# Layer 0 of a two-layer kernel rewritten: one projection of q and k with halves exchanged by transfers, scores in 64-row halves, wide attention-value groups

### Which function is being tuned?

```python
def _apply_rope(x, cos, sin):
    x1, x2 = jnp.split(x, 2, axis=-1)
    rot = jnp.concatenate([-x2, x1], axis=-1)
    return x * cos + rot * sin
...
q = (x @ Wq.T).reshape(b, s, NH, HD).transpose(0, 2, 1, 3)
k = (x @ Wk.T).reshape(b, s, NKV, HD).transpose(0, 2, 1, 3)
v = (x @ Wv.T).reshape(b, s, NKV, HD).transpose(0, 2, 1, 3)
q = _apply_rope(q, cos, sin)
k = _apply_rope(k, cos, sin)
k = jnp.repeat(k, GROUPS, axis=1)
v = jnp.repeat(v, GROUPS, axis=1)
...
scores = jnp.einsum('bhtd,bhsd->bhts', qi, ki) * mask
...
out = out.transpose(0, 2, 1, 3).reshape(b, s, NH * HD)
return out @ Wo.T
...
bw1 = _binarize(w1)
h = jnp.einsum('bsd,hd->bsh', x, bw1) + b1
h = jax.nn.gelu(h, approximate=False)
bw2 = _binarize(w2)
out = jnp.einsum('bsh,dh->bsd', h, bw2) + b2
```

### What was edited?

q is projected once per pair, two pairs to a bank; ScalarE copies it to SBUF, four transfers write it with its 32-row halves exchanged, GpSimd multiplies that by the sines, VectorE the bank by the cosines and adds. k is treated so too, with half the projections. Scores are made in six sets per element, each of three F32R terms, each term as two products of 64 rows (the two key heads of a unit), 512 columns wide, into two banks of a four-bank pair. Six masks of 128x1024 follow; the attention-value groups are four, each over two pairs. The first FFN product takes the signs of w1 as one exact F32R part (two terms) and ScalarE's gelu scales by alpha. Both layer norms' scaled rows are made by ScalarE, the residual additions by GpSimd, and the mean square for the last norm is worked out from the variance. The lists of all engines are reordered. The diff, cut to its core:

```diff
-                step(v.tensor_tensor(ta[:], ta[:], tb[:], ALU.subtract))
-                for c in range(HB):
-                    a = alpha[:, c:c + 1] if m == 0 else alpha[:, HB:HB + 1]
-                    q = slice(c * P, (c + 1) * P)
-                    step(v.scalar_tensor_tensor(tb[:, q], ta[:, q], a, src[:, q], ALU.mult, ALU.subtract))
-                v.tensor_tensor(bw[:, m, :], tb[:], src, ALU.add).then_inc(s_bw, 1)
+                if m == 0:
+                    v.tensor_tensor(bw[:, 0, :], ta[:], tb[:], ALU.subtract).then_inc(s_bw, 1)
+                else:
+                    step(v.tensor_tensor(ta[:], ta[:], tb[:], ALU.subtract))
+                    step(v.scalar_tensor_tensor(tb[:], ta[:], alpha[:, HB:HB + 1], src, ALU.mult, ALU.subtract))
+                    v.tensor_tensor(bw[:, 1, :], tb[:], src, ALU.add).then_inc(s_bw, 1)
...
+        ksb, kr, kf = sb("k_plain", [P, UNITS, S]), sb("k_turned", [P, UNITS, S]), sb("k_rope", [P, UNITS, S])
+        kkh, kkl = ([sb(f"k_rope_{n}{i}", [P, UNITS, S], F32R) for i in range(2)] for n in ("high", "low"))
         vv = [sb(f"v_rows{i}", [P, TPS, NKV * HD]) for i in range(2)]
         gh = [sb(f"gelu_h{i}", [P, HB, S]) for i in range(2)]
-        oT = [sb(f"attn_outT{i}", [P, PAIRS, S]) for i in range(2)]
-        qd = [sb(f"q_twice{i}", [P, 2, S]) for i in range(2)]
-        qs = [sb(f"q_stack{i}", [P, 2, S]) for i in range(2)]
-        qh, ql = ([sb(f"q_stack_{n}{i}", [P, 2, S], F32R) for i in range(4)] for n in ("high", "low"))
-        pp = [sb(f"probs{i}", [P, 2 * SCW]) for i in range(2)]
-        bank_q = psum("bank_q")
-        bank_s = [psum(f"bank_s{i}") for i in range(2)]
-        bank_av = [psum(f"bank_av{i}") for i in range(2)]
-        m0, m1, bank_o = psum("bank_m0"), psum("bank_m1"), psum("bank_out")
+        oT = sb("attn_outT", [P, PAIRS, S])
+        qsb, qr, qf = ([sb(f"q_{n}{i}", [P, 2, S]) for i in range(2)] for n in ("plain", "turned", "rope"))
+        qh, ql = (sb(f"q_rope_{n}", [P, PAIRS, S], F32R) for n in ("high", "low"))
+        pp = [sb(f"probs{i}", [P, 2, 512]) for i in range(SETS)]
+        bank_s = [psum(f"bank_s{i}", (P, 2, 512)) for i in range(2)]
+        bank_g = [psum(f"bank_mixed{i}") for i in range(2)]
+        bank_av, bank_o = psum("bank_av"), psum("bank_out")
         s_zero, s_zeroed = sem("s_zero_ready"), sem("s_slots_zeroed")
...
+            def turn(to, plain, signal):
+                for at in range(0, P, HD // 2):
+                    other = at ^ (HD // 2)
+                    sp.dma_start(to[at:at + HD // 2], plain[other:other + HD // 2]).then_inc(signal, 16)
+            def turn_q(h, b):
+                wait_apart(sp, (s_zero, 1), (qe_ready, 4 * b + h + 1), (q_ready, 4 * b + h - 1))
+                turn(qr[h % 2], qsb[h % 2], q_turned[h])
...
         @block.gpsimd
...
+            def sines(h, b):
+                pool.wait_ge(q_turned[h], 64 * b + 64)
+                g.tensor_tensor(qr[h % 2][:], qr[h % 2][:], over2(rope_s), ALU.mult).then_inc(qs_ready, 1)
+            def lower(h, b):
+                pool.wait_ge(qh_ready, 4 * b + h + 1)
+                half = slice(2 * h, 2 * h + 2)
+                g.tensor_tensor(ql[:, half, :], qf[h % 2][:], qh[:, half, :].bitcast(F32), ALU.subtract).then_inc(ql_ready, 1)
...
+                    norm(0, b + 1, pl1, rs1)
+                if cur:
+                    lower(2, b)
+                if prev:
+                    rows = x1[:, bass.ds(2 * b - 2, 2), :]
+                    wait_apart(pool, (s_c, 1), (xn_ready, b))
+                    g.tensor_tensor(rows, rows, b2[:].unsqueeze(1).to_broadcast([P, TPS, D]), ALU.add).then_inc(x1b, 1)
+                if cur:
+                    sines(3, b)
+                    lower(3, b)
+                if nxt:
+                    pool.wait_ge(k_turned, 64 * b + 128)
+                    g.tensor_tensor(kr[:], kr[:], over2(rope_s), ALU.mult).then_inc(ks_ready, 1)
+                    sines(0, b + 1)
+                    pool.wait_ge(kh_ready, b + 2)
+                    g.tensor_tensor(kkl[nb][:], kf[:], kkh[nb][:].bitcast(F32), ALU.subtract).then_inc(kl_ready, 1)
+                    sines(1, b + 1)
+                if prev:
+                    wait_apart(pool, (s_c, 1), (agg2, b), (xn2_ready, b - 1))
+                    norm(1, b - 1, pl2, rs2)
+                    rms(b - 1)
+                if nxt:
+                    lower(0, b + 1)
+                if prev:
+                    rows = x1[:, bass.ds(2 * b - 2, 2), :]
+                    wait_apart(pool, (s_c, 1), (xn2_ready, b))
+                    g.tensor_tensor(rows, rows, xn2[:], ALU.add).then_inc(xres_ready, 1)
+                if nxt:
+                    lower(1, b + 1)
+                    sines(2, b + 1)
...
         @block.tensor
...
+            def scores(s, b, par):
+                unit, part = s // 3, s % 3
+                keys = slice(0, P) if part != 1 else slice(P, S)
+                pairs = slice(4 * unit, 4 * unit + 4) if part == 1 else slice(4 * unit + part, 4 * unit + part + 2)
+                at = slice(P, S) if part == 1 else slice(0, S)
+                reach(pe, mask_ready, 6 * b + s - 1)
+                terms = ((kkh[par], qh), (kkh[par], ql), (kkl[par], qh))
+                for i, (keyed, asked) in enumerate(terms):
+                    for side in range(2):
+                        r = slice(side * HD, (side + 1) * HD)
+                        last = t.matmul(bank_s[s % 2][:, side, :], keyed[r, unit, keys], asked[r, pairs, at],
+                                        start=(i == 0), stop=(i == 2))
+                last.then_inc(s_done, 1)
+            def values(m, b, par):
+                unit, half = m // 2, m % 2
+                pe.wait_ge(mask_ready, 6 * b + (3 * unit + 2 if half == 0 else 3 * unit + 3))
+                reach(pe, ot_ready, 4 * b + m)
+                first, second = pp[3 * unit + 2 * half], pp[3 * unit + 1]
+                own = bank_av[:].rearrange("p (i t) -> p i t", i=2)
+                for side in range(2):
+                    g = 2 * unit + side
+                    t.matmul(bank_av[side * HD:(side + 1) * HD, :], vv[par][:, 0, g * HD:(g + 1) * HD], first[:, side, :],
+                             start=True, stop=False, skip_group_check=True)
+                for side in range(2):
+                    g = 2 * unit + side
+                    last = t.matmul(own[side * HD:(side + 1) * HD, :, P:S], vv[par][:, 1, g * HD:(g + 1) * HD],
+                                    second[:, side, 2 * half * P:2 * (half + 1) * P], start=False, stop=True, skip_group_check=True)
+                last.then_inc(av_done, 1)
+            def project_q(h, bank):
+                for i in range(2):
+                    j = 2 * h + i
+                    last = product(bank[:, i * S:(i + 1) * S], wqh[:, j, :], wql[:, j, :], xnTh[:], xnTl[:])
+                last.then_inc(q_done, 1)
...
+            def ffn_in(half, bank):
+                for i in range(2):
+                    rows = slice((2 * half + i) * P, (2 * half + i + 1) * P)
+                    t.matmul(bank[:, i * S:(i + 1) * S], sign1[:, rows], xnTh[:], start=True, stop=False)
+                    last = t.matmul(bank[:, i * S:(i + 1) * S], sign1[:, rows], xnTl[:], start=False, stop=True)
+                last.then_inc(f_done, 1)
...
             def body(b, par, cur, prev, nxt):
+                G0, G1 = bank_g
+                if cur:
+                    pe.wait_ge(kl_ready, b + 1)
+                    pe.wait_ge(ql_ready, 4 * b + 1)
+                    scores(0, b, par)
+                    pe.wait_ge(ql_ready, 4 * b + 2)
+                    scores(1, b, par)
+                if prev:
+                    values(2, b - 1, nb)
+                if cur:
+                    pe.wait_ge(gh_ready, 2 * b + 2)
+                    project_q(3, G0)
+                    pe.wait_ge(qc_ready, 4 * b + 3)
+                    reach(pe, lg_ready, b - 1)
+                    for c in range(TPS):
+                        q = slice(c * P, (c + 1) * P)
+                        last = product(G1[:, c * S:(c + 1) * S], xnTh[:, q], xnTl[:, q], wvh[:], wvl[:])
+                    last.then_inc(v_done, 1)
+                if prev:
+                    pe.wait_ge(ot_ready, 4 * b - 2)
+                    mix_heads(0)
+                if nxt:
+                    pe.wait_ge(xn_ready, b + 2)
+                        pe.wait_ge(qc_ready, 4 * b + 4)
+                    for c in range(TPS):
+                        last = t.transpose(G0[:, c * P:(c + 1) * P], xn[:, c, :], ident[:])
+                    last.then_inc(t_done, 1)
+                if prev:
+                    values(3, b - 1, nb)
+                if cur:
+                    pe.wait_ge(ql_ready, 4 * b + 3)
+                    scores(2, b, par)
+                    scores(3, b, par)
+                    pe.wait_ge(v_ready, b + 1)
+                    values(0, b, par)
+                if nxt:
```

(182 more changed lines are left out.)

410 lines of the change are left out of this document (100 added, 310 removed).

### Where does the old version spend its time?

One profiled execution on the slowest core, in us unless ns is written; L12 is line 12 of the kernel. 1 busy time (PEld: TensorE's weight loads), 2 busy tenths in 40 slices (PEclk: granted clock), 3 DMA queues, 4 the chain that ended last, 5 costly groups with the idle time before them and its releaser, 6 DMA issues. The chain is left out here.

```text
span 1916.3 us, 41695 instructions
## 1 busy us (share of the span) xinstructions
PE 1717.6 (90%) x11940; PEld 1373.0 (72%) x11941; DVE 1091.5 (57%) x2338; ACT 1071.1 (56%) x2533; POOL 901.6 (47%) x1074
## 2 busy tenths in 40 slices
PE   1999999999999999999996589969999999899866
PEld 1778787787878787778875356648999999744446
DVE  5687878778787878787784820003333333333354
ACT  1887877778787878777784111114444444322273
POOL 0565655465555556455553277768500000066635
PEclk9999999999999999999998699979999999989989
DMA  6010101011010101010112422211111111199904
GB/s 213 8 40 21 39 19 38 25 33 30 27 33 25 38 19 38 19 38 25 33 30 64 146 88 92 93 58 49 51 47 48 47 47 48 48 309 317 280 22 121
DMA packets 157929, 132.41 MB, mean 69 GB/s; under 512 B 16243, under 2 KB 146677, under 8 KB 157653
## 3 DMA queue, kind: packets, MB, share of 16 engines
q1 hardware_dynamic: 147364, 109.27, 19.4%
q0 software_dynamic: 8320, 17.19, 2.9%
q10 hardware_dynamic: 2208, 5.51, 0.9%
HBM read 80.13 MB, written 43.38 MB: 64 GB/s over the span
## 5 line engine op out<-in xcount | busy, mean ns | idle before, releaser
L418 POOL TENSOR_TENSOR q_stack_low<-q_stack,q_stack_high 128x512 fp32r<-128x512 f32 x256 | 341.7, 1335 | 429.7 <-ACT q_stack_high L555 417.4
L548 ACT ACTIVATE q_twice<-bank_q 64x256 f32<-64x256 f32 x1024 | 387.1, 378 | 136.2 <-PE bank_q L432 127.2
L618 DVE TENSOR_TENSOR probs<-bank_s,decay 128x512 f32<-128x512 f32 (+1 forms) x512 | 280.9, 549 | 62.4 <-PE bank_s L432 55.2
L1120 DVE TENSOR_TENSOR slot_rowsT_low<-bank_rowsT,slot_rowsT_high 128x128 fp32r<-128x128 f32 x136 | 39.6, 291 | 398.7 <-ACT slot_rowsT_high L1103 398.7
L627 DVE TENSOR_TENSOR q_stack<-q_twice,rope_q 128x512 f32<-128x512 f32 x256 | 236.1, 922 | 0.9 <-ACT q_twice L548 0.9
L472 PE MATMUL bank_av<-probs,v_rows 128*64 128x256 f32 (+1 forms) x2048 | 223.0, 339 | 0.0
L430 PE MATMUL bank_s<-q_stack_high,k_twice_high 128*128 128x512 f32 (+1 forms) x512 | 192.8, 376 | 17.0 <-DVE probs L618 12.9
L1099 ACT ACTIVATE silu_a<-bank_a 128x448 f32<-128x448 f32 x136 | 74.0, 544 | 220.6 <-PE bank_g L1064 220.6
L832 PE MATMUL bank_x<-wtap,x2T_back 128*128 128x256 f32 x512 | 135.8, 411 | 51.4 <-DMA x2T_back<-scratch_x2T 35.7
L555 ACT ACTIVATE q_stack_high<-q_stack 128x512 fp32r<-128x512 f32 x256 | 161.8, 632 | 35.5 <-DVE q_stack L627 30.2
L472 PEld LDWEIGHTS bank_av<-probs,v_rows 128*64 128x64 f32 x2048 | 124.2, 136 | 72.1
(11 more groups left out here) (257 smaller groups left out, 3888.5 us busy)
## 6 DMA issues: line engine op xcount, KB each, us to landing
toeplitz<-scratch_kpad SPq DMA_DIRECT2D x32, 1024.0 KB
slot_rows<-scratch_slot_in SPq DMA_DIRECT2D x136, 64.0 KB, 1.8
scratch_slot_out<-slot_result SPq DMA_DIRECT2D x136, 64.0 KB, 1.6
k_twice<-k_twice SPq DMA_DIRECT2D x64, 128.0 KB, 2.3
scratch_x2T<-x2T SPq DMA_DIRECT2D x32, 256.0 KB, 2.1
scratch_slot_in<-zero_rows SPq DMA_DIRECT2D x32, 256.0 KB, 2.3
x<-in_x SPq DMA_DIRECT2D x8, 512.0 KB, 7.1
scratch_h_rows<-h_rows SPq DMA_DIRECT2D x32, 128.0 KB, 1.9
```

Source lines behind the costliest of these rows:

```text
L418: g.tensor_tensor(ql[nq][:], qs[j % 2][:], qh[nq][:].bitcast(F32), ALU.subtract).then_inc(ql_ready, 1)
L548: last = a.activation(qd[(j + 1) % 2][half * HD:(half + 1) * HD, h, :], bank_q[h * HD:(h + 1) * HD, 0:S], ACT.Copy)
L618: v.tensor_tensor(pp[j % 2][:, columns], bank_s[c][:, 0:2 * (S - c * P)], decay[:, j, columns], ALU.mult).then_inc(mask_ready, 1)
```

### What were the times without the change?

| | us |
|---|---|
| median of 3 runs | 1919.17 (1916.98 to 1921.43) |
| profiled execution, its own time | not given apart from its span |
| profiled execution, span | 1916.3 |
| TensorE busy, whole span | 1717.6 (90%) |
| VectorE, ScalarE, GpSimd busy, whole span | 1091.5, 1071.1, 901.6 |
| from 400 to 800 us, all of it layer 0: TensorE, VectorE, ScalarE, GpSimd busy | 388.82, 318.20, 312.71, 224.04 |
| the same stretch, granted TensorE clock | 1.00 |

### Faster or slower?

The edit cost 5.2% of the run time.

The changed kernel takes 2017.04 us (median of 4 runs, 2013.72 to 2019.44) against 1918.08 us before: 1.0516 times as long, 95% interval 1.0500 to 1.0533. It was forecast at 1800 us. The profiled execution spans 2011.9 us at a mean granted TensorE clock of 0.902; before it was 1916.3 us at 0.970.

The account below looks back on a forecast made before the run. Layer 0 was taken as bound by TensorE: 30.25 us per element, less 6.4 us of work, plus 2.5 to 3 us of stalls, gives about 26.5; 3.75 saved times 32 is 120 us, so 1800 us, range 1735 to 1865.

Parts of the forecast that it names:

- The saved TensorE work: Layer 0, per element: scores, key projection, first FFN product and value groups shrink; TensorE's sum falls 6.4 us to about 23.9.
- the strongest counter-case: Layer 0 scores: 64-row halves run serially, stalls stay; 31.2 us per element, about 1950 us; chance of slower 0.07.
- the stalls: Layer 0, per element: waits on transfers, GpSimd's sums and the layer norm chain add 2.5 to 3 us.
- The chain: Layer 0: q halves pass ScalarE, transfer, GpSimd, VectorE, ScalarE, GpSimd before scores; second FFN half waits for layer norm behind.
- GpSimd's total: Layer 0, per element: q, k, both residual additions and small operations take GpSimd some 18 to 20 us, in fixed order.
- The start: Layer 0 before the change: one batch element takes 30.25 us, so 32 elements hold some 970 of the 1919 us.

### Why was the prediction wrong?

The main cause is that TensorE, which waited 0.9 us per batch element before, now waits 8.1 us in each of the 32, at the end of a chain through transfers and GpSimd's fixed list, and that in each element the granted clock drops to half in or behind these waits, for 9.2 us in the mean, which adds 2.3 us of busy time. The work saved is 6.3 us. With the exchanges left out and GpSimd's wide operations cut to an eighth, and TensorE's, ScalarE's and VectorE's work untouched, the kernel took 1756.7 us at a clock of 1.00 in layer 0: with these two links gone the loss of 99 us is gone, and the kernel is 160 us faster than before.

**The saved TensorE work was right.** The prediction took from TensorE's busy time the products that the change leaves out, and put TensorE's sum after the change at 23.9 us per element, 6.4 less. The run with the exchanges left out and GpSimd's operations cut shows 23.76 us busy at the full clock. The 64-row halves run side by side (two 512-column products every 0.23 us), so the strongest counter-case, halves in series at about 1950 us, did not happen; the time went past even that by another way, the stalls.

**The stalls were the step that failed.** The prediction added "2.5 to 3 us per element" of waiting to TensorE's work, without a sum behind it: the waits are 8.1 us. With the clock the element is 23.8 + 8.1 + 2.3 = 34.2 us, not 26.5. The chain was named rightly (ScalarE, transfer, GpSimd, VectorE, then the layer norm and the second FFN half), but its length was not added up. In one element of the changed kernel it is: 0.6 us key copy, four transfers issued in 2.4 us and landing 1.5 us later, 1.3 us sine product, 1.3 us until the next exchange has landed, three more wide GpSimd operations of 4.2 us in all ahead of the norm, 1.7 us norm, 0.9 us scaling and 1.0 us gelu on ScalarE. That is 15.2 us from the end of the key projection (503.8 us in the trace) to the end of gelu (519.0), against 9 us of TensorE's own work between them. VectorE's addition and statistics run beside it and are done at 512.4, 2.9 us before the norm starts. The prediction counted GpSimd's total (18 to 20 us per element, measured 18.7) and named the fixed order, but added up no path through it; the total wasn't the limit. With the same operations in another order on three engines, the kernel took 1969.7 us, 47 less.

**The clock was not in the sum.** The kernel before had a granted clock of 1.00 all through layer 0, and the prediction took every duration at that level. In the kernel with reordered lists, 3.5 us per element of products whose result is used nowhere, put into two of its waits, brought the clock from 0.87 to 0.99 and the time from 1969.7 to 1918.3 us. So the clock alone costs at least 51 us there. For the changed kernel itself no run shows it: with 5.1 us of such products in the wait for gelu alone, the clock rose from 0.86 to 0.94 only, and the time was 2019.5 us.

**Why no single cut helped.** Moving the norm ahead gave 3 us, which is no more than noise, halving the number of transfers 7, leaving the transfers out altogether 10 (a single run), shortening GpSimd's operations 54, and both of the last together 260. Several chains end within a few us of each other at TensorE: take one away and the next ends the wait. In the first three of these, too, TensorE's idle time fell by 0.4 to 1.3 us per element and its busy time rose by as much at the half clock, which still came in every element. Whether the clock ate the gain, or other engines' chains set the element and the slower products only filled the wait, these runs don't tell apart.

**The start was off by a little.** The element before was taken at 30.25 us, one of two that alternate; the mean is 30.95. From the mean, the same 26.5 us would have meant 142 us saved and not 120, so this error isn't why the forecast was wrong.

What stays open: how the loss divides between transfers and GpSimd's list, since their effects don't add, and how much of GpSimd's part is that it holds VectorE up, whose busy time fell by 1.0 us per element when GpSimd's operations were cut. No version with short waits and the complete computation was measured.

### What carries over to other kernels?

When a change takes work off the engine that sets the pace, and hands its inputs through more engines, add up the latency of each chain, in the order of the lists, from the instruction that starts it to the one that waits for it, and compare it with the pace-setter's work between the two; total busy time per engine says nothing about it. A pace-setter that was 97% busy has a clock to lose: with a new wait of some us, count the slower work behind it too, here 2.3 us by the estimate for 7.3 us more of waiting. When one cut of a suspected chain moves nothing, look whether another wait of the same engine grew by the same amount, and cut two links together before dropping the theory.

### What was not expected of the hardware?

The length of the half-clock stretch hardly followed the wait's. In a 5.7 us wait for gelu in the changed kernel the clock fell 2.1 us after its start and came back 13.7 us later; with the exchanges left out, it fell only 0.5 us after a 4.3 us wait had ended, and stayed down for 10.2 us. With the wait for gelu filled by products, a fall came at the end of the next wait of 1.9 us, which lies 0.7 us of work behind one of 0.7 us, and lasted 3.4 us. Yet in the kernel with reordered lists and two filled waits, most waits of 2.0 us before the second scores passed at a clock of 1.00. Of elements with equal waits some paid more: in the changed kernel every third takes 35.1 to 35.3 us and the others 33.5 to 33.7, with 13.7 and 6.8 us at half clock; and in the one with short GpSimd operations 31.0 and 33.9 us alternate.

VectorE's and GpSimd's wide operations on SBUF hold each other up. In the changed kernel VectorE's q addition takes 0.68 us alone and 1.74 us when it starts 0.08 us after a GpSimd subtraction of 1.27 us, and GpSimd's next product 1.62 instead of 1.30 us. The Trainium skill, page "SBUF — State Buffer", section "SBUF: two separate sides", says that the two engines share one pair of ports, that an operation of VectorE with two SBUF inputs takes it against GpSimd, and that the other then blocks; the 1.06 us that the addition lost are about the 1.19 us that was left of the subtraction, which agrees.
